# Recurrent block with post-norm: tanh bias, one product per slot, one loop for blocks 2 to 31, narrower filler

## Chip, cores and metric

One core of one Trainium2 chip. The metric is device time in microseconds (us) of the whole kernel; lower is better. The profiled execution is one run of the kernel before; its span is the time from the first to the last instruction of the trace.

## What is computed

The reference has a recurrent layer and a gated feed-forward layer, each with a residual and a layer norm behind it (batch 8, 512 steps, width 128, hidden width 384):

```python
u  = x @ Wi.T + bi
sp = x @ Ws.T + bs
state = tanh(state @ A.T + u_t @ B.T) + sp_t      # 512 steps, one after the other
y_t   = state @ C.T
x  = layernorm(x + ys @ Wo.T + bo)
h  = silu(x @ wg.T) * (x @ wu.T)                  # int weights scaled by 1/127
x  = layernorm(x + h @ wd.T)
```

## The kernel before

**The chain.** The 512 steps run strictly in order. The kernel keeps h, the tanh alone. Folded weights (AWs = A times Ws, BWi = B times Wi, WoC = Wo times C) turn everything that doesn't depend on the chain into products over whole blocks. A block is 16 steps of 8 rows: 128 columns. For block k a bank of PSUM, `pre_even` or `pre_odd`, gets the part of the tanh's argument that comes from x (`pre_x`, L240, and `pre_prev_x`, L245) and from the biases (`pre_bias`, L248); then `chain_step` (L232) adds A times the last h to 8 columns, ScalarE's `chain_tanh` (L193) reads them and writes the next h, and TensorE waits for it. Each matmul is written as four column tiles of 32 (`mm`, L224), each of which runs as two in float32, so that a product of 128 columns shows as x8 in the trace and a bfloat16 one as x4. All of TensorE's instructions have line L228.

**Slots.** TensorE's program is a list of slots, one for each chain step (`period`, from L287). A slot is a chain step, then a filler (`keep_warm`, L251: a bfloat16 matmul of zeros, 384 columns, whose result nobody reads), then the products that this slot carries: of the next block's argument (slots 1 to 3), and of the blocks before, for which the layers behind the chain run one and two blocks late: mix (the recurrent layer's output and residual), turn_x1 (the transpose of the normed block), gate, up, residual and down. Slot 9 carries two, `mix_bias` and `mix_x`; slots 0 to 8 and 10 to 15 of a running block carry one. In block 0 slots 11 and 15 carry two behind a filler of half length; slots without a product have a longer filler (576 columns).

**Other engines.** VectorE (L409 on) does both layer norms of a block, the copy of the transposed block (`copy_x1T`) and the gating (`hidden`); ScalarE also does the gate's tanh behind steps 13 to 15; GpSimd copies x into `x_blk`; SyncE stores y. Blocks 0 to 3 and 30, 31 are written out in TensorE's program, and blocks 4 to 29 are a loop over two blocks (L382), 13 turns.

**The opening** (L328 on). Six fillers while the first weights (`wc`) come in, then six products at full width: B Wi, Ws A, two with the biases (widened to 128 columns by VectorE), and two with x for block 0. The two x loads are `x_sb[:, 0:256]`, issued by ScalarE's queue first of all, and the remaining 1920 KB, issued by SyncE's queue behind `wc`, `wo` and `bo` (L135 to L140). ScalarE's queue also issues the feed-forward weights (L190, L191).

Of the kernel before, what the change touches and what calls it, by code (L numbers as in the profile page):

```python
# [26 lines left out]
STEPS = 16  # L27
# [11 lines left out]
COLS = 32  # L39


def post_ln_recurrent_block(nc, x_t, w_chain, w_out, bo_row, w_gate_up, w_down, out):
# [5 lines left out]
    with ctx:  # L48
# [6 lines left out]
        def sem(name):  # L55
# [3 lines left out]
        x_sb = sb("x_sb", [D, SEQ * BATCH])  # L59
# [5 lines left out]
        bo_sb = sb("bo_sb", [D, D])  # L65
# [8 lines left out]
        z_bias = sb("z_bias", [D, D])  # L74
        bs_wide, bi_wide = sb("bs_wide", [D, BLK]), sb("bi_wide", [D, BLK])
# [19 lines left out]
        mix_ps, x1T_ps, gate_ps, up_ps, down_ps = (  # L95
            bank(n) for n in ("mix_ps", "x1T_ps", "gate_ps", "up_ps", "down_ps"))
# [3 lines left out]

        last_gate = [pre[0], pre[1], gate_ps]
        last_up = [up_ps, x1T_ps, mix_ps]
# [6 lines left out]
        bo_cleared = sem("bo_cleared")  # L109
        products = sem("products")  # L110
        wide_ready = sem("wide_ready")
# [21 lines left out]
        @block.sync  # L133
        def _(sp):
            sp.dma_start(wc[:], w_chain[:, :]).then_inc(wc_loaded, 16)  # L135
            sp.dma_start(wo[:], w_out[:, :]).then_inc(wo_loaded, 16)
            sp.wait_ge(bo_cleared, 1)
            sp.dma_start(bo_sb[0:1, :], bo_row[:, :]).then_inc(wo_loaded, 16)
            a, b = X_CHUNKS[1]
            sp.dma_start(x_sb[:, a:b], x_t[:, a:b]).then_inc(x_loaded[1], 16)  # L140

            def store(k, parity):
                sp.wait_ge(y_ready, k + 1)
                sp.dma_start(out[bass.ds(k * BLK, BLK), :], y[:, parity, :]).then_inc(y_stored[parity], 16)

            with nc.sync.Fori(0, NBLK // 2) as j:
                store(j * 2, 0)
                store(j * 2 + 1, 1)
            for parity in range(2):
                sp.wait_ge(y_stored[parity], 16 * (NBLK // 2))  # L150

        @block.gpsimd
        def _(pool):
# [9 lines left out]
            nc.gpsimd.memset(bo_sb[:], 0.0).then_inc(bo_cleared, 1)  # L163
# [17 lines left out]
            with nc.gpsimd.Fori(1, NBLK // 2) as j:  # L181
                copy_x(j * 2, 0)
                copy_x(j * 2 + 1, 1)


        @block.scalar
        def _(act):
            a, b = X_CHUNKS[0]
            act.dma_start(x_sb[:, a:b], x_t[:, a:b]).then_inc(x_loaded[0], 16)
            act.dma_start(wgu_int[:], w_gate_up[:, :]).then_inc(ffn_loaded, 16)  # L190
            act.dma_start(wd_int[:], w_down[:, :]).then_inc(ffn_loaded, 16)  # L191

            def chain_tanh(k, i, parity):  # L193
# [10 lines left out]
            def period(k, parity, ffn=True):  # L204
                for i in range(STEPS):
# [4 lines left out]
            period(0, 0, ffn=False)  # L210
# [11 lines left out]
        def _(pe):  # L222
# [9 lines left out]
            def chain_step(k, i, parity):  # L232

                at = i * BATCH
                rhs = h[:, parity, at - BATCH:at] if i else h[:, 1 - parity, BLK - BATCH:BLK]
                pe.wait_ge(h_ready, k * STEPS + i)
                mm(pre[parity][:, at:at + BATCH], A_T, rhs, start=False,
                   stop=True).then_inc(z_ready, 1)
# [9 lines left out]
            def pre_bias(parity):  # L248
                mm(pre[parity][:, 0:BLK], z_bias[:], row0[:], start=False, stop=True)
# [4 lines left out]
            def mix_bias():  # L254
                mm(mix_ps[:, 0:D], row0[:], out_bias[:], start=True, stop=False)

            def mix_x(parity):
                mm(mix_ps[:, 0:D], x_blk[:, parity, BATCH:BATCH + BLK], mix_x_T[:], start=False,
                   stop=False).then_inc(x_blk_used, 1)

            def mix_h(parity):
                mm(mix_ps[:, 0:D], h[:, parity, :], WoC_T[:], start=False,
                   stop=True).then_inc(mix_ready, 1)

            def turn_x1(k, parity):

                pe.wait_ge(x1_ready, k + 1)
                mm(x1T_ps[:, 0:BLK], x1[:, parity, :], ident[:], start=True,
# [15 lines left out]
            def residual(k, first=False):  # L284

                if not first:
                    pe.wait_ge(y_ready, k)  # L287
                mm(down_ps[:, 0:D], x1_T[:], ident[:], start=True, stop=False)
# [8 lines left out]
            def period(k, parity, ffn_down=2, nxt=True):  # L297


                for i in range(STEPS):  # L300
                    chain_step(k, i, parity)
                    keep_warm(WARM)
                    if not ffn_down and 4 <= i < 8:
# [3 lines left out]
                    if i == 1 and nxt:  # L307
                        pre_x(k + 1, 1 - parity)
                    if i == 2 and nxt:
# [3 lines left out]
                    if i == 4 and ffn_down:  # L313
                        residual(k - 2, first=(ffn_down == 1))
                    if 5 <= i < 5 + HT and ffn_down:
# [10 lines left out]


            pe.wait_ge(warm_ready, 1)  # L328
            for _ in range(6):
# [16 lines left out]

            for i in range(1, STEPS):
                chain_step(0, i, 0)
                keep_warm(WARM // 2 if i in (11, 15) else WARM)
                if i in (6, 7, 10, 12, 13, 14):  # L350
                    keep_warm(192)
                if i == 1:
                    pre_x(1, 1)
                if i == 2:
                    pre_prev_x(1)
                if i == 3:
                    mm(mix_ps[:, 0:D], bs_wide[:], A_T, start=True, stop=False)
                if i == 4:
                    mm(mix_ps[:, 0:D], bi_wide[:], B_T, start=False, stop=True).then_inc(products, 1)
                if i == 5:  # L360
                    pe.wait_ge(wo_loaded, 32)
                    mm(gate_ps[:, 0:D], C, Wo_T, start=True, stop=True).then_inc(products, 1)
                if i == 8:
                    pe.wait_ge(consts_ready, 3)
                    pe.wait_ge(folded, 3)
                    pre_bias(1)
                if i == 9:
                    pe.wait_ge(folded, 4)
                    mm(up_ps[:, 0:D], Ws, WoC_T[:], start=True, stop=True).then_inc(products, 1)
                if i == 11:  # L370
                    mm(down_ps[:, 0:D], bs_wide[:], WoC_T[:], start=True, stop=False)
                    mm(down_ps[:, 0:D], row0[:], bo_sb[:], start=False, stop=True).then_inc(products, 1)
            pe.wait_ge(folded, 6)
            mix_bias()
            mix_x(0)

            pe.wait_ge(x_loaded[1], 16)
            pe.wait_ge(weights_ready, 2)
# [31 lines left out]
        def _(dve):  # L410
# [61 lines left out]
            def norm1(k, parity):  # L472
                dve.wait_ge(mix_ready, k + 1)
                v = mix_ps[:, 0:D]
                ln_out(x1[:, parity, :], v, 0, ln_root(0, ln_stats(v, 0)), x1_ready)

            def copy_x1T(k):
                dve.wait_ge(x1T_ready, k + 1)
                nc.vector.tensor_copy(x1_T[:], x1T_ps[:, 0:BLK]).then_inc(x1T_copied, 1)  # L479
# [37 lines left out]
            dve.wait_ge(consts_ready, 2)  # L517
            dve.wait_ge(wc_loaded, 16)
            nc.vector.tensor_scalar(bi_wide[:], ones[:], bi_col, None, ALU.mult).then_inc(wide_ready, 1)
            nc.vector.tensor_scalar(bs_wide[:], ones[:], bs_col, None, ALU.mult).then_inc(wide_ready, 1)  # L520
            dve.wait_ge(products, 1)
            nc.vector.tensor_copy(BWi_T, gate_ps[:, 0:D]).then_inc(folded, 1)
            dve.wait_ge(products, 2)
            nc.vector.tensor_copy(AWs_T, up_ps[:, 0:D]).then_inc(folded, 1)
            dve.wait_ge(products, 3)
            nc.vector.tensor_copy(z_bias[:], mix_ps[:, 0:D]).then_inc(folded, 1)
            dve.wait_ge(products, 4)
            nc.vector.tensor_copy(WoC_T[:], gate_ps[:, 0:D]).then_inc(folded, 1)
            dve.wait_ge(products, 5)
            nc.vector.tensor_tensor(mix_x_T[:], ident[:], up_ps[:, 0:D], ALU.add).then_inc(folded, 1)  # L530
            dve.wait_ge(products, 6)
            nc.vector.tensor_copy(out_bias[:], down_ps[:, 0:D]).then_inc(folded, 1)
# [7 lines left out]
            copy_x1T(0)  # L540
            hidden(0)
            norm1(1, 1)
            copy_x1T(1)
# [3 lines left out]
            copy_x1T(2)  # L547
# [5 lines left out]
            def period(k, parity, stored):  # L553

                norm1(k - 1, 1 - parity)
                copy_x1T(k - 1)
# [12 lines left out]
            v = mix_ps[:, 0:D]  # L569
# [15 lines left out]
            copy_x1T(LAST)  # L585
# [40 lines left out]
```

## Time and profile before

| | us |
|---|---|
| median of 3 runs | 309.22 (308.72 to 309.39) |
| profiled execution, whole | 308.92 |
| its span in the trace | 307.2 |
| TensorE busy, by modelled ends | 297.0 |
| ScalarE busy | 108.4 |
| VectorE busy | 191.0 |

In a timeline each row is a group of like instructions: start, time from the first start to the last end, engine, line, operation, output<-inputs, shapes, number of instructions; a bracket says how long the engine was idle before it and what ended that. A time of 0.40 for x8 overlaps the next row, since matmuls are pipelined: the distance from one row's start to the next is what a group costs its engine. "issue" in a bracket is a wait that ended with nothing that the profile shows. Rows of a DMA queue give packets, MB, and the share of the 16 DMA engines' time in the stretch; queue q8 carries instructions of the program, q1 SyncE's transfers.

### The profile page before, as it was taken

How to read it: one execution, taken by the hardware profiler on the slowest of the kernel's cores; microseconds unless marked ns; L12 is line 12 of the kernel's file. 1: busy time of each engine (PE TensorE's matmuls, PEld its weight loads, DVE VectorE, ACT ScalarE, POOL GpSimd, SP SyncE). 2: the span in 40 equal slices, each digit the busy share in tenths (PEclk: the TensorE clock that was granted, in tenths of full speed). 3: DMA queues.
4: the chain of work that ended last, by engine and by line, in shares of the span. 5: the costliest groups of instructions: out<-in, count | busy, mean ns of one | idle time of the engine just before them, and what ended most of it. 6: DMA issues, size and time to landing. Idle time of an engine off the chain costs nothing.

```text
span 307.2 us, 24843 instructions
## 1 busy us (share of the span) xinstructions
PE 297.0 (97%) x10668; PEld 192.8 (63%) x10668; DVE 191.0 (62%) x815; ACT 108.4 (35%) x609; POOL 10.7 (3%) x40
## 2 busy tenths in 40 slices
PE   7899999999999999999999999999999999999993
PEld 4456666666666666666666666666666666666552
DVE  1234665667666666676667667666766766666675
ACT  1223333333333333333333333333333333333310
POOL 2000000000000000000000000000000000000000
PEclk9999999999999999999999999999999999999999
DMA  7300000000000000000000000000000000000000
GB/s 273 132 4 4 15 13 4 15 9 9 9 9 9 0 9 9 9 9 9 9 0 9 9 9 9 9 9 7 2 9 9 9 9 9 9 0 13 13 14 19
DMA packets 5499, 5.57 MB, mean 18 GB/s; under 512 B 609, under 2 KB 5090, under 8 KB 5346
## 3 DMA queue, kind: packets, MB, share of 16 engines
q1 hardware_dynamic: 5042, 4.46, 4.4%
q10 hardware_dynamic: 432, 0.72, 0.7%
q8 instruction: 22, 0.36, 0.5%
q14 instruction: 3, 0.02, 0.0%
HBM read 3.08 MB, written 2.10 MB: 17 GB/s over the span
## 4 chain that ended last, share of the span: by engine, by line
PE 94%; DVE 2%; issue 1%; DMA 1%; ACT 0%; DVEq 0%
PE warm_ps L228 30%; PE pre_even L228 16%; PE pre_odd L228 16%; PE down_ps L228 9%; PE gate_ps L228 7%; PE up_ps L228 7%; PE mix_ps L228 7%; PE x1T_ps L228 2%; DMA wc<-w_chain 1%; DVE rs L448 0%; ACT h L195 0%; DVE rs L455 0%; DVE stats L425 0%; DVE gt L486 0%; DVE mv L431 0%
## 5 line engine op out<-in xcount | busy, mean ns | idle before, releaser
L228 PE MATMUL warm_ps<-warm 128*32 128x384 bf16 (+3 forms) x2156 | 182.5, 325 | 1.3 <-DVE warm L515 1.3
L195 ACT ACTIVATE h<-pre_even 128x8 f32<-128x8 f32 x256 | 45.4, 177 | 95.2 <-PE pre_even L228 95.2
L195 ACT ACTIVATE h<-pre_odd 128x8 f32<-128x8 f32 x256 | 45.4, 177 | 89.8 <-PE pre_odd L228 89.8
L228 PEld LDWEIGHTS pre_even<-h,wc 128*32 128x32 f32 x2040 | 42.1, 108 | 43.5 <-ACT h L195 42.6
L228 PEld LDWEIGHTS pre_odd<-h,wc 128*32 128x32 f32 x2048 | 41.9, 108 | 42.8 <-ACT h L195 41.7
L228 PEld LDWEIGHTS warm_ps<-warm 128*32 128x32 bf16 x2156 | 63.7, 99 | 2.9 <-DVE warm L515 1.3
L228 PE MATMUL pre_even<-h,wc 128*32 128x8 f32 x2040 | 63.7, 186 | 1.4 <-issue 0.8
L228 PE MATMUL pre_odd<-h,wc 128*32 128x8 f32 x2048 | 63.7, 186 | 0.8 <-issue 0.3
L448 DVE SCALAR_TENSOR_TENSOR rs<-rs 128x1 f32<-128x1 f32 x192 | 42.1, 219 | 6.8
L486 DVE SCALAR_TENSOR_TENSOR gt<-th,gate_ps 128x384 f32<-128x384 f32 x31 | 17.2, 554 | 34.5 <-ACT th L201 34.5
L228 PE MATMUL down_ps<-wd,hid 128*32 128x128 f32 x768 | 37.7, 271 | 0.5 <-DVE hid L490 0.5
L228 PE MATMUL up_ps<-x_T,wgu 128*32 128x128 f32 x752 | 37.6, 271 | 0.0
L228 PE MATMUL gate_ps<-x_T,wgu 128*32 128x128 f32 x752 | 37.6, 271 | 0.0
L455 DVE SCALAR_TENSOR_TENSOR rs<-rs 128x1 f32<-128x1 f32 x192 | 30.5, 159 | 6.5
L479 DVE COPY x_T<-x1T_ps 128x128 f32<-128x128 f32 x32 | 9.3, 291 | 37.5 <-PE x1T_ps L228 37.5
L228 PEld LDWEIGHTS down_ps<-wd,hid 128*32 128x32 f32 x768 | 23.8, 107 | 3.6 <-DVE hid L490 0.8
L228 PEld LDWEIGHTS up_ps<-x_T,wgu 128*32 128x32 f32 x752 | 24.1, 108 | 3.1
L228 PEld LDWEIGHTS gate_ps<-x_T,wgu 128*32 128x32 f32 x752 | 24.0, 108 | 3.2
L201 ACT ACTIVATE th<-gate_ps 128x128 f32<-128x128 f32 x94 | 25.6, 272 | 0.0
L173 POOL COPY x_blk<-x_sb 128x136 f32 (+1 forms) x31 | 9.3, 300 | 260.3 <-PE mix_ps L228 260.3
L490 DVE TENSOR_TENSOR hid<-gt,up_ps 128x384 f32<-128x384 f32 x31 | 17.2, 554 | 1.1
L431 DVE BATCH_NORM_AGGREGATE mv<-stats 128x2 f32<-128x6 f32 x64 | 11.6, 182 | 6.0
(83 smaller groups left out, 251.2 us busy)
## 6 DMA issues: line engine op xcount, KB each, us to landing
out<-y SPq DMA_DIRECT2D x32, 64.0 KB, 1.5
x_sb<-x_t SPq DMA_DIRECT2D x1, 1920.0 KB, 8.8
wgu_int<-w_gate_up ACTq DMA_DIRECT2D x1, 384.0 KB, 4.3
wc<-w_chain SPq DMA_DIRECT2D x1, 257.0 KB, 3.4
wd_int<-w_down ACTq DMA_DIRECT2D x1, 192.0 KB, 4.3
x_sb<-x_t ACTq DMA_DIRECT2D x1, 128.0 KB, 3.6
wo<-w_out SPq DMA_DIRECT2D x1, 128.0 KB
bo_sb<-bo_row SPq DMA_DIRECT2D x1, 0.5 KB
```

The costliest lines, as they stand in the source:

```text
L173: nc.gpsimd.tensor_copy(x_blk[:, parity, :], x_sb[:, bass.ds(k * BLK - BATCH, BATCH + BLK)]).then_inc(x_blk_ready, 1)
L195: nc.scalar.activation(h[:, parity, i * BATCH:(i + 1) * BATCH], pre[parity][:, i * BATCH:(i + 1) * BATCH], TANH).then_inc(h_ready, 1)
L201: nc.scalar.activation(th[:, j, :], gate_ps[:, j * BLK:(j + 1) * BLK], TANH, scale=0.5).then_inc(th_ready, 1)
L228: last = nc.tensor.matmul(out[c:c + COLS, :], lhsT[:, c:c + COLS], rhs, start=start, stop=stop, skip_group_check=True)
L431: return signal(nc.vector.bn_aggr(mv[:, n, :], stats[:, n, :]))
L448: return signal(nc.vector.scalar_tensor_tensor(out=t, in0=r, scalar=nh, in1=r, op0=ALU.mult, op1=ALU.mult))
L455: return signal(nc.vector.scalar_tensor_tensor(out=r, in0=t, scalar=1.5, in1=r, op0=ALU.add, op1=ALU.mult))
L479: nc.vector.tensor_copy(x1_T[:], x1T_ps[:, 0:BLK]).then_inc(x1T_copied, 1)
L486: gated = signal(nc.vector.scalar_tensor_tensor(out=gt[:], in0=th[:], scalar=1.0, in1=tiles(gate_ps), op0=ALU.add, op1=ALU.mult))
L490: nc.vector.tensor_tensor(hid[:], gt[:], tiles(up_ps), ALU.mult).then_inc(hid_ready, 1)
```

## The change

It does five things. The chain's bias becomes the bias operand of the tanh (`z_bias`, two columns: one for step 0, one for all others), so `pre_bias` and the widened biases go. `mix_bias` moves from slot 9 to slot 3, where `pre_bias` was, into one of two banks that `mix` and `x1T` of a block now share by parity. Blocks 2 to 31 are one loop of 15 turns; the last block makes the argument of a block 32 that nobody reads, from 128 zero columns added to `x_sb`. The filler of blocks 1 to 31 is one column tile (32 columns of weights) in place of four, with the same 384 columns streamed; block 0 keeps four. The opening multiplies single columns of bias, takes step 0 first, and SyncE issues all but `wc` after `wc` has landed, the feed-forward weights last.

```diff
 def _(sp):
     sp.dma_start(wc[:], w_chain[:, :]).then_inc(wc_loaded, 16)
+    sp.wait_ge(wc_loaded, 16)
     sp.dma_start(wo[:], w_out[:, :]).then_inc(wo_loaded, 16)
-    sp.wait_ge(bo_cleared, 1)
-    sp.dma_start(bo_sb[0:1, :], bo_row[:, :]).then_inc(wo_loaded, 16)
+    sp.dma_start(bo_sb[:], bo_row[:, :]).then_inc(wo_loaded, 16)
     a, b = X_CHUNKS[1]
     sp.dma_start(x_sb[:, a:b], x_t[:, a:b]).then_inc(x_loaded[1], 16)
+    sp.dma_start(wgu_int[:], w_gate_up[:, :]).then_inc(ffn_loaded, 16)
+    sp.dma_start(wd_int[:], w_down[:, :]).then_inc(ffn_loaded, 16)
...
-                                     pre[parity][:, i * BATCH:(i + 1) * BATCH],
-                                     TANH).then_inc(h_ready, 1)
+                                     z(k, i, parity), TANH, bias=bias).then_inc(h_ready, 1)
...
+            def keep_warm_tile(columns):
+                nc.tensor.matmul(warm_ps[0:COLS, 0:columns], warm[:, 0:COLS], warm[:, 0:columns],
+                                 start=True, stop=True, skip_group_check=True)
...
                 for i in range(STEPS):
                     chain_step(k, i, parity)
-                    keep_warm(WARM)
-                    if not ffn_down and 4 <= i < 8:
+                    keep_warm_tile(WARM)
+                    if not down_job and 4 <= i < 8:
                         keep_warm(192)
...
-                    if i == 3 and nxt:
-                        pre_bias(1 - parity)
+                    if i == 3:
+                        mix_bias(parity)
...
                     if i == 9:
-                        mix_bias()
                         mix_x(parity)
+                    if i == 10 and not down_job:
+                        pe.wait_ge(weights_ready, 2)
...
             mm(gate_ps[:, 0:D], Wi, B_T, start=True, stop=True).then_inc(products, 1)
+            mm(down_ps[:, 0:1], B_T, bi_col, start=True, stop=False)
+            mm(down_ps[:, 1:2], B_T, bi_col, start=False, stop=False)
+            mm(down_ps[:, 1:2], A_T, bs_col, start=False, stop=True).then_inc(products, 1)
             mm(up_ps[:, 0:D], Ws, A_T, start=True, stop=True).then_inc(products, 1)
-            pe.wait_ge(wide_ready, 2)
-            mm(pre[0][:, 0:BLK], B_T, bi_wide[:], start=True, stop=False)
-            mm(pre[0][:, BATCH:BLK], A_T, bs_wide[:, 0:BLK - BATCH], start=False, stop=False)
             pe.wait_ge(folded, 1)
             pe.wait_ge(x_loaded[0], 16)
-            mm(pre[0][:, 0:BLK], BWi_T, x_sb[:, 0:BLK], start=False, stop=False)
-            pe.wait_ge(folded, 2)
-            mm(pre[0][:, BATCH:BLK], AWs_T, x_sb[:, 0:BLK - BATCH], start=False,
-               stop=True).then_inc(z_ready, 1)
+            mm(z(0, 0, 0), BWi_T, x_sb[:, 0:BATCH], start=True, stop=True).then_inc(z_ready, 1)
+            mm(pre[1][:, BATCH:HEAD], BWi_T, x_sb[:, BATCH:HEAD], start=True, stop=False)
+            mm(pre[0][:, HEAD:BLK], BWi_T, x_sb[:, HEAD:BLK], start=True, stop=False)
+            pe.wait_ge(folded, 3)
+            mm(pre[1][:, BATCH:HEAD], AWs_T, x_sb[:, 0:HEAD - BATCH], start=False, stop=True)
...
-            period(1, 1, ffn_down=0)
-            period(2, 0, ffn_down=1)
-            period(3, 1)
-            with nc.tensor.Fori(2, NBLK // 2 - 1) as j:
+            period(1, 1, down_job=False)
+            with nc.tensor.Fori(1, NBLK // 2) as j:
                 period(j * 2, 0)
                 period(j * 2 + 1, 1)
-            period(LAST - 1, 0)
-            period(LAST, 1, nxt=False)
```

HEAD is 32. In block 0 the products are spread so that no slot has two; of the second x product the columns from HEAD on come in slot 1, `mix_bias` in slot 11 and `mix_x` in slot 13.

## Rows read from the trace of the kernel before

**Rows 1.** The page: span, and granted clock by slices

```profile
span 307.2 us, 24843 instructions
...
PEclk9999999999999999999999999999999999999999
```

**Rows 2.** Timeline of ScalarE: the tanh of two slots of block 10, 9 and 10

```profile
104.26 0.18 ACT L195 ACTIVATE h<-pre_even 128x8 f32<-128x8 f32 x1 [0.37 <-PE pre_even L228]
104.97 0.18 ACT L195 ACTIVATE h<-pre_even 128x8 f32<-128x8 f32 x1 [0.53 <-PE pre_even L228]
```

**Rows 3.** Timeline of TensorE: slot 9 of block 10

```profile
104.03 0.34 PE L228 MATMUL warm_ps<-warm 128*32 128x384 bf16 x4
104.19 0.40 PE L228 MATMUL mix_ps<-out_bias,row 128*32 128x128 f32 x8
104.41 0.40 PE L228 MATMUL mix_ps<-mix_x_T,x_blk 128*32 128x128 f32 x8
```

**Rows 4.** Timeline of TensorE: slots 6 and 7 of block 0, filler alone

```profile
10.57 0.25 PE L228 MATMUL pre_even<-h,wc 128*32 128x8 f32 x8
10.65 0.42 PE L228 MATMUL warm_ps<-warm 128*32 128x384 bf16 x8
11.11 0.25 PE L228 MATMUL pre_even<-h,wc 128*32 128x8 f32 x8
```

**Rows 5.** Timeline of VectorE: the copy of the transposed block, block 10

```profile
104.11 0.29 DVE L479 COPY x_T<-x1T_ps 128x128 f32<-128x128 f32 x1 [1.14 <-PE x1T_ps L228]
```

**Rows 6.** ScalarE timeline, blocks 0 to 5: late steps, a regular one (35.70)

```profile
13.03 0.18 ACT L195 ACTIVATE h<-pre_even 128x8 f32<-128x8 f32 x1 [1.42 <-PE pre_even L228]
...
20.82 0.18 ACT L195 ACTIVATE h<-pre_odd 128x8 f32<-128x8 f32 x1 [0.91 <-PE pre_odd L228]
...
35.70 0.18 ACT L195 ACTIVATE h<-pre_odd 128x8 f32<-128x8 f32 x1 [0.20 <-PE pre_odd L228]
...
46.04 0.18 ACT L195 ACTIVATE h<-pre_even 128x8 f32<-128x8 f32 x1 [0.73 <-PE pre_even L228]
49.84 0.18 ACT L195 ACTIVATE h<-pre_even 128x8 f32<-128x8 f32 x1 [0.90 <-PE pre_even L228]
...
53.56 0.18 ACT L195 ACTIVATE h<-pre_even 128x8 f32<-128x8 f32 x1 [0.49 <-PE pre_even L228]
...
57.03 0.18 ACT L195 ACTIVATE h<-pre_odd 128x8 f32<-128x8 f32 x1 [0.57 <-PE pre_odd L228]
```

**Rows 7.** Timeline of TensorE: where the first of them arose

```profile
12.54 0.27 PE L228 MATMUL pre_odd<-row,z_bias 128*32 128x128 f32 x1 [0.79 <-issue]
```

**Rows 8.** DMA queues: 8 to 10, 10 to 10.2, 12 to 44.6, 44.6 to 62, 62 to 277 us

```profile
q1 hardware_dynamic: 50, 0.75, 87.8%
...
q8 instruction: 1, 0.02, 31.7%
...
q8 instruction: 9, 0.15, 1.9%
...
q8 instruction: 5, 0.08, 1.9%
...
q1 hardware_dynamic: 3456, 1.57, 2.6%
```

**Rows 9.** Timeline of SyncE's queue: issue of the large x load

```profile
2.15 0.35 SPq L140 DMA_DIRECT2D x_sb<-x_t  x1
```

**Rows 10.** Timeline of TensorE: the opening

```profile
1.27 2.67 PE L228 MATMUL warm_ps<-warm 128*32 128x496 bf16 x24 [1.27 <-DVE warm L515]
4.27 0.66 PE L228 MATMUL gate_ps<-wc 128*32 128x128 f32 x8 [0.33 <-DMA wc<-w_chain]
4.69 0.65 PE L228 MATMUL up_ps<-wc 128*32 128x128 f32 x8
...
7.30 0.25 PE L228 MATMUL pre_even<-h,wc 128*32 128x8 f32 x8 [0.30 <-ACT h L195]
```

**Rows 11.** Timeline of TensorE: its last products

```profile
301.32 0.89 PE L228 MATMUL down_ps<-wd,hid 128*32 128x128 f32 x24
```

More of the change, by code:

```diff
@@ L39 @@
 COLS = 32
+HEAD = 32
 def post_ln_recurrent_block(nc, x_t, w_chain, w_out, bo_row, w_gate_up, w_down, out):
@@ L94, in post_ln_recurrent_block, with mix, x1T, z @@
         pre = [bank("pre_even"), bank("pre_odd")]
-        mix_ps, x1T_ps, gate_ps, up_ps, down_ps = (
-            bank(n) for n in ("mix_ps", "x1T_ps", "gate_ps", "up_ps", "down_ps"))
+        mix_bank = [bank("mix_even"), bank("mix_odd")]
+        gate_ps, up_ps, down_ps = (bank(n) for n in ("gate_ps", "up_ps", "down_ps"))
         warm_ps = bank("warm_ps")
+        def mix(parity):
+            return mix_bank[parity][:, 0:D]
+        def x1T(parity):
+            return mix_bank[parity][:, D:D + BLK]
+        def z(k, i, parity):
+            at = i * BATCH
+            if isinstance(k, int) and k == 0 and i == 0:
+                return mix_bank[0][:, 0:BATCH]
+            if isinstance(k, int) and k == 0 and at < HEAD:
+                return pre[1][:, at:at + BATCH]
+            return pre[parity][:, at:at + BATCH]
         last_gate = [pre[0], pre[1], gate_ps]
-        last_up = [up_ps, x1T_ps, mix_ps]
+        last_up = [up_ps, mix_bank[0], mix_bank[1]]
         wc_loaded, wo_loaded, ffn_loaded = sem("wc_loaded"), sem("wo_loaded"), sem("ffn_loaded")
@@ L162, in _ @@
                                     channel_multiplier=1).then_inc(consts_ready, 1)
-            nc.gpsimd.memset(bo_sb[:], 0.0).then_inc(bo_cleared, 1)
+            nc.gpsimd.memset(out_bias[:], 0.0).then_inc(consts_ready, 1)
+            nc.gpsimd.memset(x_sb[:, SEQ * BATCH:], 0.0).then_inc(consts_ready, 1)
+            pool.wait_ge(consts_ready, 5)
             def copy_x(k, parity, first=False):
@@ L183, in _ @@
                 copy_x(j * 2 + 1, 1)
+            copy_x(NBLK, 0)
         @block.scalar
@@ L189, in _, with chain_tanh @@
             act.dma_start(x_sb[:, a:b], x_t[:, a:b]).then_inc(x_loaded[0], 16)
-            act.dma_start(wgu_int[:], w_gate_up[:, :]).then_inc(ffn_loaded, 16)
-            act.dma_start(wd_int[:], w_down[:, :]).then_inc(ffn_loaded, 16)
-            def chain_tanh(k, i, parity):
+            def chain_tanh(k, i, parity, bias=z_bias[:, 1:2]):
                 act.wait_ge(z_ready, k * STEPS + i + 1)
                 nc.scalar.activation(h[:, parity, i * BATCH:(i + 1) * BATCH],
-                                     pre[parity][:, i * BATCH:(i + 1) * BATCH],
-                                     TANH).then_inc(h_ready, 1)
+                                     z(k, i, parity), TANH, bias=bias).then_inc(h_ready, 1)
             def gate_tanh(k, j, gate_ps=gate_ps, tile=0):
@@ L202, in gate_tanh, with period @@
                                      scale=0.5).then_inc(th_ready, 1)
-            def period(k, parity, ffn=True):
-                for i in range(STEPS):
+            def period(k, parity, ffn=True, first=0):
+                for i in range(first, STEPS):
                     chain_tanh(k, i, parity)
@@ L208, in period @@
                         gate_tanh(k - 1, i - 13)
-            period(0, 0, ffn=False)
+            act.wait_ge(folded, 2)
+            chain_tanh(0, 0, 0, bias=z_bias[:, 0:1])
+            period(0, 0, ffn=False, first=1)
             period(1, 1)
@@ L236, in chain_step @@
                 pe.wait_ge(h_ready, k * STEPS + i)
-                mm(pre[parity][:, at:at + BATCH], A_T, rhs, start=False,
+                mm(z(k, i, parity), A_T, rhs, start=False,
                    stop=True).then_inc(z_ready, 1)
@@ L246, in pre_prev_x, with mix_bias @@
                 mm(pre[parity][:, 0:BLK], AWs_T, x_blk[:, parity, 0:BLK], start=False, stop=False)
-            def pre_bias(parity):
-                mm(pre[parity][:, 0:BLK], z_bias[:], row0[:], start=False, stop=True)
+            def keep_warm_tile(columns):
+                nc.tensor.matmul(warm_ps[0:COLS, 0:columns], warm[:, 0:COLS], warm[:, 0:columns],
+                                 start=True, stop=True, skip_group_check=True)
             def keep_warm(columns):
                 mm(warm_ps[:, 0:columns], warm[:, 0:128], warm[:, 0:columns], start=True, stop=True)
-            def mix_bias():
-                mm(mix_ps[:, 0:D], row0[:], out_bias[:], start=True, stop=False)
+            def mix_bias(parity):
+                mm(mix(parity), row0[:], out_bias[:], start=True, stop=False)
             def mix_x(parity):
-                mm(mix_ps[:, 0:D], x_blk[:, parity, BATCH:BATCH + BLK], mix_x_T[:], start=False,
+                mm(mix(parity), x_blk[:, parity, BATCH:BATCH + BLK], mix_x_T[:], start=False,
                    stop=False).then_inc(x_blk_used, 1)
             def mix_h(parity):
-                mm(mix_ps[:, 0:D], h[:, parity, :], WoC_T[:], start=False,
+                mm(mix(parity), h[:, parity, :], WoC_T[:], start=False,
                    stop=True).then_inc(mix_ready, 1)
@@ L267, in turn_x1 @@
                 pe.wait_ge(x1_ready, k + 1)
-                mm(x1T_ps[:, 0:BLK], x1[:, parity, :], ident[:], start=True,
+                mm(x1T(parity), x1[:, parity, :], ident[:], start=True,
                    stop=True).then_inc(x1T_ready, 1)
@@ L282, in up, with residual @@
                     last.then_inc(up_ready, 1)
-            def residual(k, first=False):
-                if not first:
-                    pe.wait_ge(y_ready, k)
+            def residual(k):
+                pe.wait_ge(y_ready, k + 1)
                 mm(down_ps[:, 0:D], x1_T[:], ident[:], start=True, stop=False)
@@ L306, in period @@
                         mix_h(1 - parity)
-                    if i == 1 and nxt:
+                    if i == 1:
                         pre_x(k + 1, 1 - parity)
-                    if i == 2 and nxt:
+                    if i == 2:
                         pre_prev_x(1 - parity)
-                    if i == 3 and nxt:
-                        pre_bias(1 - parity)
-                    if i == 4 and ffn_down:
-                        residual(k - 2, first=(ffn_down == 1))
-                    if 5 <= i < 5 + HT and ffn_down:
+                    if i == 3:
+                        mix_bias(parity)
+                    if i == 4 and down_job:
+                        residual(k - 2)
+                    if 5 <= i < 5 + HT and down_job:
                         down(k - 2, i - 5)
@@ L335, in _ @@
             mm(gate_ps[:, 0:D], Wi, B_T, start=True, stop=True).then_inc(products, 1)
+            mm(down_ps[:, 0:1], B_T, bi_col, start=True, stop=False)
+            mm(down_ps[:, 1:2], B_T, bi_col, start=False, stop=False)
+            mm(down_ps[:, 1:2], A_T, bs_col, start=False, stop=True).then_inc(products, 1)
             mm(up_ps[:, 0:D], Ws, A_T, start=True, stop=True).then_inc(products, 1)
-            pe.wait_ge(wide_ready, 2)
-            mm(pre[0][:, 0:BLK], B_T, bi_wide[:], start=True, stop=False)
-            mm(pre[0][:, BATCH:BLK], A_T, bs_wide[:, 0:BLK - BATCH], start=False, stop=False)
             pe.wait_ge(folded, 1)
             pe.wait_ge(x_loaded[0], 16)
-            mm(pre[0][:, 0:BLK], BWi_T, x_sb[:, 0:BLK], start=False, stop=False)
-            pe.wait_ge(folded, 2)
-            mm(pre[0][:, BATCH:BLK], AWs_T, x_sb[:, 0:BLK - BATCH], start=False,
-               stop=True).then_inc(z_ready, 1)
+            mm(z(0, 0, 0), BWi_T, x_sb[:, 0:BATCH], start=True, stop=True).then_inc(z_ready, 1)
[3 more added lines that the diff above has]
+            mm(pre[1][:, BATCH:HEAD], AWs_T, x_sb[:, 0:HEAD - BATCH], start=False, stop=True)
             for i in range(1, STEPS):
                 chain_step(0, i, 0)
-                keep_warm(WARM // 2 if i in (11, 15) else WARM)
-                if i in (6, 7, 10, 12, 13, 14):
+                keep_warm(WARM)
+                if i in (2, 3, 7, 10, 12, 14):
                     keep_warm(192)
                 if i == 1:
+                    mm(pre[0][:, HEAD:BLK], AWs_T, x_sb[:, HEAD - BATCH:BLK - BATCH], start=False,
+                       stop=True)
+                if i == 4:
                     pre_x(1, 1)
-                if i == 2:
+                if i == 5:
                     pre_prev_x(1)
[L356 to L360, printed above, removed]
+                if i == 6:
                     pe.wait_ge(wo_loaded, 32)
@@ L363, in _ @@
                 if i == 8:
[L364 to L367, printed above, removed]
                     pe.wait_ge(folded, 4)
                     mm(up_ps[:, 0:D], Ws, WoC_T[:], start=True, stop=True).then_inc(products, 1)
+                if i == 9:
+                    nc.tensor.matmul(down_ps[0:1, 0:D], bs_col, WoC_T[:], start=True, stop=True,
+                                     skip_group_check=True).then_inc(products, 1)
                 if i == 11:
[L371 to L378, printed above, removed]
-            period(1, 1, ffn_down=0)
-            period(2, 0, ffn_down=1)
-            period(3, 1)
-            with nc.tensor.Fori(2, NBLK // 2 - 1) as j:
+                    pe.wait_ge(folded, 6)
+                    mix_bias(0)
+                if i == 13:
+                    mix_x(0)
+            period(1, 1, down_job=False)
+            with nc.tensor.Fori(1, NBLK // 2) as j:
                 period(j * 2, 0)
                 period(j * 2 + 1, 1)
-            period(LAST - 1, 0)
-            period(LAST, 1, nxt=False)
             pe.wait_ge(h_ready, SEQ)
@@ L473, in norm1, with copy_x1T @@
                 dve.wait_ge(mix_ready, k + 1)
-                v = mix_ps[:, 0:D]
+                v = mix(parity)
                 ln_out(x1[:, parity, :], v, 0, ln_root(0, ln_stats(v, 0)), x1_ready)
-            def copy_x1T(k):
+            def copy_x1T(k, parity):
                 dve.wait_ge(x1T_ready, k + 1)
-                nc.vector.tensor_copy(x1_T[:], x1T_ps[:, 0:BLK]).then_inc(x1T_copied, 1)
+                nc.vector.tensor_copy(x1_T[:], x1T(parity)).then_inc(x1T_copied, 1)
             def tiles(ps):
@@ L515, in _ @@
             nc.vector.memset(warm[:], 0.0).then_inc(warm_ready, 1)
[L517 to L520, printed above, removed]
             dve.wait_ge(products, 1)
@@ L523, in _ @@
             dve.wait_ge(products, 2)
+            nc.vector.tensor_copy(z_bias[:], down_ps[:, 0:2]).then_inc(folded, 1)
+            dve.wait_ge(products, 3)
             nc.vector.tensor_copy(AWs_T, up_ps[:, 0:D]).then_inc(folded, 1)
-            dve.wait_ge(products, 3)
-            nc.vector.tensor_copy(z_bias[:], mix_ps[:, 0:D]).then_inc(folded, 1)
+            dve.sem_inc(y_ready, 1)
             dve.wait_ge(products, 4)
             nc.vector.tensor_copy(WoC_T[:], gate_ps[:, 0:D]).then_inc(folded, 1)
+            dve.wait_ge(consts_ready, 4)
             dve.wait_ge(products, 5)
@@ L531, in _ @@
             dve.wait_ge(products, 6)
-            nc.vector.tensor_copy(out_bias[:], down_ps[:, 0:D]).then_inc(folded, 1)
+            nc.vector.tensor_tensor(out_bias[0:1, :], bo_sb[:], down_ps[0:1, 0:D],
+                                    ALU.add).then_inc(folded, 1)
             dve.wait_ge(ffn_loaded, 32)
@@ L539, in _ @@
             norm1(0, 0)
-            copy_x1T(0)
+            copy_x1T(0, 0)
             hidden(0)
             norm1(1, 1)
-            copy_x1T(1)
+            copy_x1T(1, 1)
             norm2(0, 0)
@@ L546, in _ @@
             norm1(2, 0)
-            copy_x1T(2)
+            copy_x1T(2, 0)
             norm2(1, 1)
@@ L555, in period @@
                 norm1(k - 1, 1 - parity)
-                copy_x1T(k - 1)
+                copy_x1T(k - 1, 1 - parity)
                 norm2(k - 2, parity, stored)
@@ L568, in _ @@
             dve.wait_ge(mix_ready, LAST + 1)
-            v = mix_ps[:, 0:D]
+            v = mix(1)
             first = ln_guess(0, ln_half(0, ln_moments(0, ln_stats(v, 0))))
@@ L584, in _ @@
             second = ln_square(1, second)
-            copy_x1T(LAST)
+            copy_x1T(LAST, 1)
             second = ln_improve(1, second)
```

13 lines of the change are left out of this document (5 added, 8 removed).

## Prediction

> **What bounds the kernel now.** TensorE is busy for 297.0 of 307.2 us, but these ends are modelled, so I read the distances between starts, first on ScalarE, whose tanh marks every chain step. A regular step shows 0.18 us of tanh and 0.37 of idle time that TensorE's chain product ends [rows 2]: 0.545 us from start to start with the digits that are rounded off. Is that the chain's own round trip, or TensorE's load? A slot with 576 filler columns and no product takes 11.11 - 10.57 = 0.54 [rows 4], and one with 384 columns and one product takes as much [rows 2]. Two loads, one time: it is the round trip (tanh, signal, matmul, signal). By distances TensorE needs 0.08 for the chain product [rows 4], 0.16 for the filler and 0.22 for one product [rows 3], 0.46 in all, so that it has up to 0.08 to spare. With two products it needs 0.68 and is over by 0.14; slot 9 shows about that, 0.16: 104.97 - 104.26 = 0.71, idle time 0.53 in place of 0.37 [rows 2]. So 512 steps of 0.545 make 279 us, and what can be won is what lies on top: slot 9, the opening, the tail, and the late steps of blocks 0 to 5 [rows 6]. One of these arose in the middle of a product, where TensorE stood 0.79 us for "issue", for nothing that the profile shows [rows 7]. I take it for program code that had not come: the instruction queue moved 14 packets between 12 and 62 us, five of them in the stretch in which the loop first runs, and no row of it stands in 62 to 277 us, where the loop repeats and no step is that late [rows 8].
>
> **Slot 9, and the bias.** `pre_bias` leaves slot 3 and `mix_bias` leaves slot 9 for it. Slot 3 keeps one product and its 0.545; the removed product gains nothing there, as the round trip covered it. Slot 9 falls from 0.71 to 0.545 in each of blocks 1 to 31: 31 x 0.16 = 5.0 us. In block 0 two slots carried two products behind half a filler, over by 0.16 - 0.08 = 0.08 each by the same arithmetic: 0.2. What could be late next is the gate of slot 10, which needs VectorE's copy of the transposed block. That copy starts at 104.11, takes 0.29 and followed 1.14 us of idle VectorE [rows 5]; the gate's product can't start before chain product and filler of slot 10, some 104.26 + 0.18 + 0.05 + 0.24 = 104.73. 0.3 to spare. VectorE, with 191 us over 32 blocks, has 6.0 us of work in a block of now 16 x 0.545 = 8.72. The bias operand replaces a constant one in the same instruction: nothing. `mix_bias` now writes a bank that VectorE isn't reading, as mix alternates: nothing.
>
> **Filler.** One column tile streams the same 384 columns, 0.16 us, and the other tiles wait behind it in order; a slot that has 0.08 to spare is neither gained from nor hurt. What it changes is the code: a slot has 8 loads and 8 matmuls for the chain, as many for a product, and 1 of each for the filler in place of 4: 34 instructions in place of 40.
>
> **Code waits behind the first.** Idle time over the regular 0.37 (0.20 where a gate's tanh comes between): 0.54, 0.36, 0.53, 0.29, 0.20 [rows 6], and two smaller ones between the first two of these, 0.4 together: seven, 2.3 us. They come some 3.8 us apart (46.04 to 49.84 [rows 6]); six instructions fewer of 40 stretch the same code over 15% more time, some 0.5 us, which is about what is missing. TensorE's program also has four copies of a block in place of eight. I leave 0.6 us: 1.7 gained. Bounds: all 2.3, or nothing.
>
> **The opening, and the first code wait.** `wc` is there at 4.27 and the second chain product starts at 7.30 [rows 10]; six products lie between, at 0.42 each (4.27 to 4.69 [rows 10]), which is the lower clock, 1.2 GHz: the page prints 9 throughout [rows 1], but the same shape costs 0.22 later. After the change nine smaller ones stand there: two full (0.84), three of one column, x in pieces of 8, 24 and 96 columns, a last one of 24. A piece of 8 columns costs 0.08 at the higher clock, so 0.16 here at most; I sum 0.84 + 6 x 0.14 + 0.32 = 2.0 and 0.1 of waits: chain product two starts at 6.4, 0.9 earlier. The clock need not rise earlier, so the first slots may cost some 0.4 more each.
>
> This head start is mostly given back. The fetch behind the first code wait started at 10.0 to 10.2, when the large x load ended: that load filled the DMA engines to 88% from 8 to 10 us [rows 8]. TensorE went on at 12.54 [rows 7], 2.4 after it. That x load is issued at 2.15 now [rows 9]; after the change it waits for `wc` (4.2) and for two issues of some 0.4, so 5.0. It then meets fewer transfers, and moves its 1.92 MB at 0.75 MB per 2 us or somewhat faster [rows 8]: I let it end at 10.7, 0.6 later. If the fetch waits for it again, TensorE resumes at 13.1 or so, 0.6 later than now, and since the opening has 48 instructions more, one slot (0.545) sooner in the chain. Step 9 of block 0 then comes 1.0 to 1.2 us later than now; I take 1.0 lost for opening and first wait together. Bounds: if the fetch isn't held, there is no wait and 1.3 is gained; if it is held until the feed-forward weights are in too, now queued behind x on the same queue (0.59 MB, some 1.5 us), 2.8 is lost.
>
> The Trainium skill, in "DMA: Bandwidth & Descriptors", section "Queues, rings and completion order", says that a DMA engine goes round the queues that have work, and drains one packet, typically 9 to 17 descriptors, before it switches. By that rule the fetch would wait for x alone, and the sum would stay; the trace, where it started as x ended, can't yet tell this from waiting for all that is queued.
>
> **The tail** is the same code behind the last step: nothing.
>
> **Sum**, against the profiled execution of 308.92 (span 307.2, 1.7 around it): 308.92 - 5.0 - 0.2 - 1.7 + 1.0 = 303.0. The median of the runs is 0.3 above this execution: 303.3.
>
> **Rivals.**
> *The fetch is not held (13%):* step 9 comes 1.3 sooner, code waits vanish: 309.2 - 5.2 - 2.3 - 1.3 = 300.4. For it: code is a different queue. Against: the start at 10.0 to 10.2 [rows 8].
> *It is held by every load (12%):* 309.2 - 5.2 + 2.8 = 306.8 with no code wait shortened, 305.1 with.
> *Slot 9 ends on another wait (4%),* as the copy of x1: all but its 5.0 remains, 308.3, near no change. Against: 0.3 to spare [rows 5].
> *The clock falls (11%), slower.* The place is every slot of blocks 1 to 31. A quarter of the array streams the filler, and if the grant follows how much of the array works, it could fall to 1.2 GHz. There a slot needs twice 0.46, 0.92, against 0.545: 0.38 each. The point from which it decides is 6/0.38 = 16 of 496 slots. A slow slot is busier, so I let half be slow: 248 x 0.38 = 94, some 397 us. For it: no stretch of the trace runs on such a filler. Against: the products, which keep four tiles, are 0.22 of each 0.545, and after the last product, over at 302.2, TensorE stood idle for 5 us with the grant still at 9 [rows 1, 11], so it isn't quick to fall; a longer first code wait alone won't do it.
> *Loop turns cost a fetch (3%), slower.* 15 turns in place of 13, and no code behind the loop but the tail. If each jump back cost what the late step at 49.84 did, 0.53 [rows 6], the 15 would add 8: 311. Against: the 13 turns of now show no packet of instructions [rows 8].
> The Trainium skill, in "Runtime: NRT & Kernel Launch", section "Instruction fetch mechanics", warns that a taken branch whose target isn't in the window breaks the sequential prefetch, and prefers unrolled code. The trace disagrees for a loop of this size, by the row just named.
>
> **How the numbers follow.** 57% for the forecast, whose own range is 301.8 to 304.8. From 300.6 to 306.6 the first two rivals are in, but for their ends: some 82%. A measurement of this kernel tells 0.2% (0.6 us) from no change. Faster: forecast, first two rivals and half of the third, 0.84. Same: 0.02. Slower: clock and loop, 0.14.
>
> **What would show it.** Right: the idle time before the tanh of step 10 is 0.37 in all blocks and blocks of 8.72 us; late steps of blocks 1 to 3 at 0.2 or less; a tanh of block 0 late by 2 us or more, and the instruction packet starting as x ends. Wrong: a granted clock under 1.00 in the loop, products 0.43 apart; a regular step other than 0.545; late steps in every second block.

## Result: slower by 12%, and the profile after

The changed kernel takes 347.12 us in the median (346.95 to 347.25), the kernel before, measured with it, 309.29: a ratio of 1.1227, 95% interval 1.1208 to 1.1247. The forecast was 303.3, faster. The page of the changed kernel, its head and two of its groups of instructions:

```profile
span 345.5 us, 21470 instructions
...
PEclk9899999999999999999999999999999999999998
...
L213 ACT ACTIVATE h<-pre_odd,z_bias 128x8 f32<-128x8 f32 x259 | 69.3, 268 | 87.6 <-PE pre_odd L247 87.6
L213 ACT ACTIVATE h<-pre_even,z_bias 128x8 f32<-128x8 f32 x252 | 67.5, 268 | 86.0 <-PE pre_even L247 86.0
```

The same two groups in the kernel before, from its page:

```profile
L195 ACT ACTIVATE h<-pre_even 128x8 f32<-128x8 f32 x256 | 45.4, 177 | 95.2 <-PE pre_even L228 95.2
L195 ACT ACTIVATE h<-pre_odd 128x8 f32<-128x8 f32 x256 | 45.4, 177 | 89.8 <-PE pre_odd L228 89.8
```

One instruction of the chain has become longer: the tanh, from 177 to 268 ns. Its row before names no input but the bank; after, `z_bias` stands among the inputs. The timeline of ScalarE in the changed kernel, against [rows 2]:

```profile
104.28 0.27 ACT L213 ACTIVATE h<-pre_odd,z_bias 128x8 f32<-128x8 f32 x1 [0.37 <-PE pre_odd L247]
104.91 0.27 ACT L213 ACTIVATE h<-pre_odd,z_bias 128x8 f32<-128x8 f32 x1 [0.37 <-PE pre_odd L247]
105.55 0.27 ACT L213 ACTIVATE h<-pre_odd,z_bias 128x8 f32<-128x8 f32 x1 [0.37 <-PE pre_odd L247]
```

The idle time between two tanhs is 0.37 as before, in slot 9 too. All 0.09 us that a step has gained in length are the tanh's own. Since from block 1 on the chain waits for nothing else, each of them counts: 512 x 0.091 = 46.6 us. Of the span's 345.5 - 307.2 = 38.3 us that leaves -8.3 for all the rest: -5.0 is slot 9, and the late steps of [rows 6], 3.4 together, are gone. What little is left over lies in the opening and in block 0, where three steps are 0.2 longer each, about 0.6 together. That is the account, to be tested.

### The profile page after: what moved, and what is told of

It is laid out like the page before. It is cut to its first block, busy times and chain, and to the rows that moved or that the text cites. A ratio compares the mean times of both kernels' runs of the same rounds, so it can differ in the third digit from the quotient of the medians.

```text
span 345.5 us, 21470 instructions
## 1 busy us (share of the span) xinstructions
PE 330.9 (96%) x8950; PEld 175.7 (51%) x8950; DVE 190.6 (55%) x813; ACT 154.6 (45%) x609; POOL 11.2 (3%) x42
## 4 chain that ended last, share of the span: by engine, by line
PE 93%; issue 2%; DVE 2%; ACT 1%; DMA 1%; DVEq 0%; ACTq 0%
PE pre_odd L247 21%; PE pre_even L247 20%; PE warm_ps L269 17%; PE down_ps L247 9%; PE gate_ps L247 7%; PE up_ps L247 7%; PE mix_even L247 5%; PE mix_odd L247 5%; ACT h L213 1%; DMA wc<-w_chain 1%; PE warm_ps L247 1%; ACT L213 0%; DVE rs L458 0%; DVE rs L465 0%; DVE stats L435 0%
## 5 line engine op out<-in xcount | busy, mean ns | idle before, releaser
L269 PE MATMUL warm_ps<-warm 128*32 128x384 bf16 x496 | 160.1, 323 | 0.0
L213 ACT ACTIVATE h<-pre_odd,z_bias 128x8 f32<-128x8 f32 x259 | 69.3, 268 | 87.6 <-PE pre_odd L247 87.6
L213 ACT ACTIVATE h<-pre_even,z_bias 128x8 f32<-128x8 f32 x252 | 67.5, 268 | 86.0 <-PE pre_even L247 86.0
L247 PEld LDWEIGHTS pre_even<-h,wc 128*32 128x32 f32 x2016 | 40.3, 108 | 70.2 <-ACT h L213 69.9
L247 PE MATMUL down_ps<-wd,hid 128*32 128x128 f32 x768 | 49.8, 274 | 0.5 <-DVE hid L500 0.5
L247 PE MATMUL up_ps<-x_T,wgu 128*32 128x128 f32 x752 | 50.2, 274 | 0.0
L247 PE MATMUL gate_ps<-x_T,wgu 128*32 128x128 f32 x752 | 50.1, 274 | 0.0
L269 PEld LDWEIGHTS warm_ps<-warm 128*32 128x32 bf16 x496 | 49.2, 99 | 0.0
L489 DVE COPY x_T<-mix_even 128x128 f32<-128x128 f32 x16 | 4.7, 292 | 30.2 <-PE mix_even L247 30.2
L489 DVE COPY x_T<-mix_odd 128x128 f32<-128x128 f32 x16 | 4.7, 292 | 27.8 <-PE mix_odd L247 27.8
```

The source lines that it names most:

```text
L247: last = nc.tensor.matmul(out[c:c + COLS, :], lhsT[:, c:c + COLS], rhs, start=start, stop=stop, skip_group_check=True)
L269: nc.tensor.matmul(warm_ps[0:COLS, 0:columns], warm[:, 0:COLS], warm[:, 0:columns], start=True, stop=True, skip_group_check=True)
L489: nc.vector.tensor_copy(x1_T[:], x1T(parity)).then_inc(x1T_copied, 1)
```

## Experiments

The theory: the bias operand, read from a column in memory, costs each tanh 0.09 us, on the chain, and the rest of the change does about what was forecast. The rivals: the step got longer through the narrow filler, or through the banks now shared.

**The operand taken out.** The chain's bias is left out of the computation in this kernel and in the four-tile variant of it below.

```diff
-                                     z(k, i, parity), TANH, bias=bias).then_inc(h_ready, 1)
+                                     z(k, i, parity), TANH).then_inc(h_ready, 1)
```

> The changed kernel with the tanh's bias operand taken out, all else kept; the chain's bias is left out of the computation. Theory (the operand costs 0.09 us in each of 512 tanhs, on the chain): the tanh falls from 0.268 to 0.177 us, a regular step from 0.636 to 0.545, and the time by 511 x 0.091 = 46.5, from 347.1 to about 300.6. Rival (the step is longer because of the narrow filler or the shared banks): tanh and step stay, about 347.

Measured: 301.52 us (300.4 to 301.77), 0.9721 of the kernel before, interval 0.9694 to 0.9748. Timeline of ScalarE:

```profile
100.00 0.18 ACT L213 ACTIVATE h<-pre_even 128x8 f32<-128x8 f32 x1 [0.37 <-PE pre_even L247]
100.54 0.18 ACT L213 ACTIVATE h<-pre_even 128x8 f32<-128x8 f32 x1 [0.37 <-PE pre_even L247]
```

Filler and banks are as in the changed kernel, and step and time are back. The operand is the loss.

**The operand alone, on the kernel before.**

```diff
+            nc.gpsimd.memset(zero[:], 0.0).then_inc(zero_ready, 1)
...
-                                     TANH).then_inc(h_ready, 1)
+                                     TANH, bias=zero[:, 0:1]).then_inc(h_ready, 1)
```

> The kernel before with one thing added: a column of zeros as the bias operand of the chain's tanh. Theory: 309.2 + 46.5 = about 355.7, slot 9 still longer than the others by what the two products take beyond the longer round trip (0.71 against 0.636). Since slot 9 is bound by TensorE, its 31 slots may gain less: 353 to 356. Rival (operand free): 309.

Measured: 349.53 (one run), below the 353 to 356 that was expected, though far from 309. Group and timeline of ScalarE:

```profile
L198 ACT ACTIVATE h<-pre_odd,zero 128x8 f32<-128x8 f32 x256 | 68.4, 267 | 87.9 <-PE pre_odd L232 87.9
```

```profile
44.03 0.27 ACT L198 ACTIVATE h<-pre_odd,zero 128x8 f32<-128x8 f32 x1 [0.37 <-PE pre_odd L232]
44.74 0.27 ACT L198 ACTIVATE h<-pre_odd,zero 128x8 f32<-128x8 f32 x1 [0.44 <-PE pre_odd L232]
```

A column of zeros costs the same 0.09 as the real bias, and nothing else of the change is needed for it. The 46.6 shrinks in two places. Slot 9 (44.03 to 44.74) is bound by TensorE and stays at 0.71, so that 31 of the steps cost nothing more: 2.8. And the longer steps cover the code waits, none of which is left to see: 3.4. 309.2 + 46.6 - 2.8 - 3.4 = 349.6. (The sum leaves out that the first tanh comes 0.46 later here, so part of the close agreement is chance.) My expectation had the first of these and had missed the second.

**The wide filler.**

```diff
-                    keep_warm_tile(WARM)
+                    keep_warm(WARM)
```

> The changed kernel with the filler of blocks 1 to 31 back in four column tiles. Theory (the filler is hidden either way): regular step 0.636, 347 within 1. Rival (narrow filler slows the step): well under 347.

Measured: 346.12 (one run). The step is 0.636 in every slot, as with the narrow filler. The time is 1.0 under the changed kernel; that difference lies in the opening: the first tanh comes at 6.50 in place of 6.89, and the three longer steps of block 0 are gone. The clock, which fell in the changed kernel at 9 to 12.6 us (its row stands further down), stayed up here:

```profile
9.00:12.60 3.60, 3.46 (x107) 1.64 (x103) 0.61 (x3) 1.60 (x6) 0.00 (x0) 1.00 0.95 391
```

The filler's width is hidden at this step.

**The wide filler without the operand.** Both edits above.

> As the first of these kernels (no bias operand, the chain's bias left out), with the four-tile filler: 40 instructions in a slot in place of 34 at the short step. Theory (code waits come from instructions per time): late steps of 0.1 to 0.5 us come back in blocks 1 to 4, 0.5 to 2 us more than the first kernel. Rival (the waits went because of the shorter program or the freed DMA): no late step, the same time as the first.

Measured: 302.79 (one run). From ScalarE's timeline in blocks 2 and 3, the late steps:

```profile
30.80 0.18 ACT L213 ACTIVATE h<-pre_even 128x8 f32<-128x8 f32 x1 [0.85 <-PE pre_even L247]
...
34.61 0.18 ACT L213 ACTIVATE h<-pre_odd 128x8 f32<-128x8 f32 x1 [0.74 <-PE pre_odd L247]
...
38.06 0.18 ACT L213 ACTIVATE h<-pre_odd 128x8 f32<-128x8 f32 x1 [0.54 <-PE pre_odd L247]
...
42.47 0.18 ACT L213 ACTIVATE h<-pre_odd 128x8 f32<-128x8 f32 x1 [0.96 <-PE pre_odd L247]
```

Over the regular 0.37 (0.20 for the second, where a gate's tanh comes between) they are 0.48, 0.54, 0.17 and 0.59, 1.8 together. The first kernel of this section, with 34 instructions in a slot, has nothing over 0.04 there. At the longer step of 0.636 us, 40 instructions in a slot brought no late step either, in the run before this one and with the operand alone. So the narrow filler does have a worth, through the code waits, at the short step alone.

**A version without the loss.** The chain's bias is a product again, from a row made in the opening; slot 3 has it. Slot 9 has both mix products and gives up its filler instead.

```diff
-                    keep_warm_tile(WARM)
+                    if i != 9:
+                        keep_warm_tile(WARM)
...
-                        mix_bias(parity)
+                        pre_bias(1 - parity)
...
                     if i == 9:
+                        mix_bias(parity)
                         mix_x(parity)
...
+            nc.tensor.matmul(gate_ps[0:1, 0:D], bi_col, B_T, start=True, stop=False,
+                             skip_group_check=True)
+            nc.tensor.matmul(gate_ps[0:1, 0:D], bs_col, A_T, start=False, stop=True,
+                             skip_group_check=True).then_inc(products, 1)
```

> The changed kernel, complete, with the chain's bias as a product again from block 1 on (slot 3) and both mix products in slot 9, which gives up its filler; block 0 keeps the operand for its first 4 steps. Theory (the operand was the whole loss): steps of 0.545 us in every slot, slot 9 too (0.08 for the chain and 0.43 for two products are 0.51), 301 to 302, some 2.5% under the kernel before. Rival (slot 9 stays over, at about 0.6): 303.

Measured: 301.29 (301.22 to 301.61), 0.9728 of the kernel before, interval 0.9669 to 0.9787: faster than both kernels, and complete. Timeline of TensorE, slot 9:

```profile
108.49 0.25 PE L251 MATMUL pre_odd<-h,wc 128*32 128x8 f32 x8
108.57 0.41 PE L251 MATMUL mix_odd<-out_bias,row 128*32 128x128 f32 x8
108.79 0.40 PE L251 MATMUL mix_odd<-mix_x_T,x_blk 128*32 128x128 f32 x8
```

0.08 + 0.22 + 0.22 fits: the slot takes 0.55. Timeline of ScalarE there:

```profile
108.80 0.18 ACT L217 ACTIVATE h<-pre_odd 128x8 f32<-128x8 f32 x1 [0.37 <-PE pre_odd L251]
109.35 0.18 ACT L217 ACTIVATE h<-pre_odd 128x8 f32<-128x8 f32 x1 [0.37 <-PE pre_odd L251]
```

Dropping one filler gains what the operand was brought in for.

**The opening.** In the changed kernel ScalarE's wait for the bias (`folded`) stands ahead of its first tanh, and the table load of the tanh stands behind that wait. ScalarE's timeline there, and TensorE's:

```profile
5.60 1.28 ACT L213 ACT_TABLE_LOAD   x1 [5.60 <-PE mix_even L247]
6.89 0.27 ACT L213 ACTIVATE h<-mix_even,z_bias 128x8 f32<-128x8 f32 x1
```

```profile
5.16 0.29 PE L247 MATMUL mix_even<-x_sb,prev_x_T 128*32 128x8 f32 x8
...
7.21 0.25 PE L247 MATMUL pre_odd<-h,wc 128*32 128x8 f32 x8 [1.15 <-ACT h L213]
```

The first argument is there at about 5.45, and the tanh comes at 6.89, the second chain product at 7.21: 0.09 before [rows 10], where I had 0.9. To take the load away, a tanh of eight constant columns ahead of the wait:

```diff
+            act.wait_ge(consts_ready, 1)
+            nc.scalar.activation(th[:, 0, 0:BATCH], ones[:, 0:BATCH], TANH)
```

> The same with a tanh of a constant ahead of ScalarE's first wait, so that the table load (1.28 us, at 5.60 in the changed kernel) comes during the weight load. Theory (the load stood on the path of the opening): first tanh at about 5.5 in place of 6.9, 1 us less than without. Rival (the first code wait, which ends with a fetch, takes it back): first tanh earlier, but step 9 of block 0 at the same time, no gain; or the lower clock lasts into the chain and takes part of it.

> The changed kernel with the early tanh alone, operand kept. Theory: 1.3 us less than 347.1, about 345.8, and TensorE without its 1.15 us of idle time at 7.2. Rival: no change, since the first steps run at the lower clock.

Measured: 301.64 (301.01 to 302.36) with the product bias, no different from 301.29 without; 347.3 on the changed kernel (one run), no different from 347.1. ScalarE in the first of them:

```profile
5.56 0.27 ACT L219 ACTIVATE h<-mix_even,z_bias 128x8 f32<-128x8 f32 x1 [2.82 <-PE mix_even L253]
...
11.96 0.18 ACT L219 ACTIVATE h<-pre_even 128x8 f32<-128x8 f32 x1 [2.28 <-PE pre_even L253]
```

The first tanh does come 1.2 sooner (5.56 against 6.78 without), and the first code wait gives it back: 2.28 - 0.37 = 1.9. Without the early tanh no step of block 0 is longer by more than 0.3; its first six cost 1.0 more together, 0.36 by the operand that four of them keep, the rest while products still start 0.42 apart, at the lower clock. With the operand kept it is the same: the first tanh comes at 5.62 in place of 6.89, and the ninth stands 1.8 for code:

```profile
12.61 0.27 ACT L215 ACTIVATE h<-pre_even,z_bias 128x8 f32<-128x8 f32 x1 [2.15 <-PE pre_even L249]
```

An earlier chain only waits longer for its instructions there; a stretch of lower clock behind the wait took some more in both. The rival of the first expectation held, the code wait. Of the second it held in the time alone: it had named the lower clock of the first steps, which cost them 0.1 there.

**No narrow filler** in blocks 1 to 31 of the kernel with the product bias (its block 1 keeps 192 columns in slots 4 to 7):

```diff
-                    if i != 9:
-                        keep_warm_tile(WARM)
```

> The kernel with the product bias, without the narrow filler in blocks 1 to 31. Theory (the filler holds the clock): the granted clock falls under 1.00 in the loop, products stand 0.43 apart in such stretches and steps get longer than 0.545: well over 302. Rival (products and chain alone hold it): clock 1.00 and 301 to 302, with fewer late steps if any.

Measured: 302.43 (one run). Its stretches 10 to 21, 21 to 24.5 and 24.5 to 280 us (busy time of each engine with its instructions, then the granted clock, DMA share, GB/s):

```profile
10.00:21.00 11.00, 9.66 (x314) 5.18 (x306) 4.02 (x16) 3.28 (x19) 0.30 (x1) 1.00 0.26 101
21.00:24.50 3.50, 3.34 (x88) 2.13 (x88) 0.29 (x1) 0.99 (x6) 0.30 (x1) 0.51 0.02 5
24.50:280.00 255.50, 232.64 (x7724) 111.58 (x7720) 171.09 (x726) 98.38 (x558) 8.78 (x29) 1.00 0.03 8
```

The clock fell to 1.2 GHz once, from 21 to 24.5 us, in block 1. It fell behind four slots, from 19 to 21 us, that carry neither product nor narrow filler, only 192 columns, and in which TensorE stood idle for 0.20 us each. With the narrow filler (the kernel with the product bias) the same stretch kept its clock:

```profile
21.00:24.50 3.50, 3.50 (x126) 2.21 (x125) 0.29 (x1) 1.46 (x9) 0.30 (x1) 1.00 0.02 5
```

From 24.5 on it stood at full, over 255 us, without any filler. So the theory of this run was wrong for the loop; that the thin slots brought the fall is likely by their place, not shown. One run doesn't say how often such a stretch comes.

## Why the prediction was wrong

**The step that failed** is "The bias operand replaces a constant one in the same instruction: nothing." I had taken the tanh's instruction to read a bias anyhow. The row of [rows 2] said otherwise, in what it doesn't name: `h<-pre_even` has one input. The operand measured 0.09 us in four kernels (268 or 267 against 177 ns), times 512, on the one path that sets the time. It belonged among the terms without a row, to be bounded from both sides; I bounded nothing. The sum without it is 345.5 - 46.6 = 298.9 in the span, and the run without the operand shows 300.0: forecast 301.3 (303.0 less 1.7).

The Trainium skill has it, in "ScalarE: Activation LUTs", section "What ACT_TABLE_LOAD costs": an activation with immediate scale and bias takes 186 ns plus 0.833 for each element, and each operand that points to a [128,1] column adds about 93 ns. The traces agree on the operand, with 91 ns; for the whole instruction on eight columns without the operand the Trainium skill's figures give an estimate of 186 + 0.833 x 8 = 193 ns, where the trace has 177, and the measured one counts. The prediction didn't use this section of the Trainium skill; by its figure the forecast would have been 303 + 512 x 0.093 = 351, an estimate that the 347.1 comes near.

**Slot 9** was right: from block 1 on 0.545 in all slots without the operand, within 0.04, and 0.636 in all with it. The copy of the transposed block didn't become late.

**The filler** was right: hidden (346.1 against 347.1 with the wide one at 0.636 a step in both), and worth something by its fewer instructions.

**Code waits.** I left 0.6 us behind the first; at the short step nothing over 0.04 was left in the loop's first turn, and with the wide filler 1.8. The mechanism stood, the size was the bound "all 2.3". (34 in place of 40 instructions stretch the same code over 40/34, 18% more time, not 15%.)

**The opening, and the first code wait.** Two errors. I missed what was queued behind the new wait on ScalarE, the table load, which took back the 0.9 us. And the fetch did not wait for the x load to end. DMA queues of the run without the operand, 9.8 to 10.9 us and 10.9 to 11.5 us, and the x load's size and its time from issue to landing:

```profile
q1 hardware_dynamic: 31, 0.45, 99.6%
q8 instruction: 1, 0.02, 5.5%
...
q1 hardware_dynamic: 49, 0.18, 73.7%
...
x_sb<-x_t SPq DMA_DIRECT2D x1, 1920.0 KB, 8.7
```

The instruction packet moves while x still fills the engines. The load, issued at 4.75, landed at about 13.4, where I had let it end at 10.7. In the kernel before, too, it landed at about 10.9 (issued at 2.15, 8.8 to landing), behind the start of the fetch at 10.0 to 10.2; I had read the fetch as coming with its end. The rule that the prediction takes from the Trainium skill, "DMA: Bandwidth & Descriptors", section "Queues, rings and completion order", that an engine goes round its queues packet by packet, fits this trace; the wait for all of x that I drew from it isn't in it. TensorE, in the same run, stood for the fetch:

```profile
12.25 0.26 PE L247 MATMUL warm_ps<-warm 128*32 128x192 bf16 x1 [1.34 <-issue]
```

That is 1.34, where I had a tanh late by 2 or more, and TensorE goes on at 12.25, 0.85 before my 13.1. Block 1 began 0.07 later than in the kernel before (17.08 against 17.01), where the sum had 0.8 (1.0 less the 0.2 of block 0). So the rival "the fetch is not held" had the mechanism, but not its price: a wait remained. The late table load cost little here, since an earlier chain waits longer, as the runs with the early tanh show.

In the changed kernel itself no such wait shows. Its packet began at 9.5 us, and 2.4 later, as long as it took in the run without the operand, TensorE had only just come to that place: its steps are longer, and its clock had fallen for a while. That this let the fetch come in time is my reading. The stretches 9 to 12.6 and 12.6 to 343 us of the changed kernel:

```profile
9.00:12.60 3.60, 3.48 (x88) 2.57 (x92) 0.29 (x1) 1.14 (x5) 0.00 (x0) 0.53 0.94 385
12.60:343.00 330.40, 321.05 (x8718) 170.04 (x8710) 188.95 (x808) 151.22 (x600) 9.38 (x31) 1.00 0.02 7
```

What sets the moment at which a fetch begins stays open: with the product bias it began at 9.4 us with the early tanh and at 8.6 without, though TensorE had come further in the first, and with the wide filler and the operand at 7.4.

**The rivals.** The slower ones named the wrong places. The clock held in the loop on the narrow filler (1.00 from 12.6 on), and 15 turns of the loop cost no late step. The stretch of lower clock at 9 to 12.6 us lies in block 0, whose filler is wide, behind 1.15 us in which TensorE stood idle. What brought it isn't shown: without the operand TensorE stood idle for 1.06 us at the same place, and the clock stayed up.

## What to carry to other kernels

On a chain of dependent steps, price every operand of the instruction that is on it: one that moves "for free" into another instruction has its own cost, and it is multiplied by the number of steps. Read what a row names as input, and where the new form of an instruction has no row, bound it from both sides or look up its price. And where a slot is over its time by a product, look first for what in it does nothing: leaving out one filler gave the 5 us that the operand was meant to give.

## What was not expected of the hardware

A column as bias costs 91 ns on eight columns of work, with the real bias as with zeros. The loop held the full clock without any filler, by products and chain alone (1.00 over 255 us, one run), while the clock of the opening came and went between kernels that differ by one instruction on ScalarE. One profile of each doesn't show that this instruction is the reason. And an earlier start of the chain by 1.2 or 1.3 us gained nothing, since it stood 1.9 or 1.8 us for code within its first nine steps.
